# Recommender tower on one core: where four layer-1 halves stand among the pair groups, and layer 2 taken output by output with a split last output

**Trace summary.** One profiled execution on the slowest core, in us unless ns is written; L12 is line 12 of the kernel. 1 busy time (PEld: TensorE's weight loads), 2 busy tenths in 40 slices (PEclk: granted clock), 3 DMA queues, 4 the chain that ended last, 5 costly groups with the idle time before them and its releaser, 6 DMA issues.

```text
span 187.6 us, 4092 instructions
## 1 busy us (share of the span) xinstructions
PE 174.1 (93%) x1766; PEld 59.9 (32%) x1766; DVE 148.9 (79%) x147; ACT 52.9 (28%) x52; POOL 105.8 (56%) x114
## 2 busy tenths in 40 slices
PE   6789788889999999999999999799999997998992
PEld 6434323233332233232323323223323242332340
DVE  1898999989599899899899999768899985770502
ACT  3875596898100201112110111102110111111501
POOL 2687777877877777777777777778600022202000
PEclk9969999999999999999999999999999999999999
DMA  5996130341055970220000010000000000000000
GB/s 153 350 410 254 17 98 14 108 124 19 14 153 102 330 285 14 73 106 18 13 15 14 14 17 11 14 18 12 3 0 0 3 0 0 5 0 0 3 0 0
DMA packets 7786, 13.07 MB, mean 70 GB/s; under 512 B 2164, under 2 KB 4728, under 8 KB 7768
## 3 DMA queue, kind: packets, MB, share of 16 engines
q1 hardware_dynamic: 4552, 11.15, 17.2%
q0 software_dynamic: 3072, 1.58, 4.8%
q10 hardware_dynamic: 144, 0.08, 0.3%
HBM read 12.67 MB, written 0.00 MB: 68 GB/s over the span
## 4 chain that ended last, share of the span: by engine, by line
PE 84%; ACT 8%; DVE 3%; DMA 2%; issue 2%; DVEq 0%; ACTq 0%
PE ps_t L679 27%; PE ps_z L693 27%; PE ps_x L727 9%; PE ps_x L642 7%; PE ps_t L738 4%; PE ps_t L673 3%; ACT hot_act L508 3%; ACT hot_act L510 3%; DMA ids<-ids_oh 2%; PE ps_t L713 2%; PE ps_x L654 2%; PE ps_z L642 1%; PE ps_t L706 1%; DVE hot_dve L556 1%; PE ps_t L642 1%
## 5 line engine op out<-in xcount | busy, mean ns | idle before, releaser
L596 DVE TENSOR_TENSOR prod<-ps_t,xt 128x1024 f32<-128x1024 f32 x100 | 116.7, 1218 | 18.3 <-PE ps_t L679 15.6
L485 POOL DMA_INDIRECT emb<-tbl,idx x96 | 94.5, 985 | 32.8 <-issue 29.0
L679 PE MATMUL ps_t<-xt,w_sb 32*128 32x512 f32 x360 | 54.3, 640 | 0.0
L693 PE MATMUL ps_z<-prod,ones 128*32 128x512 f32 x400 | 53.3, 605 | 0.0
L493 POOL TENSOR_TENSOR late_z<-late_z,tbl_oh 128x512 f32<-128x512 f32 x8 | 10.2, 1289 | 30.6 <-ACT tbl_oh L537 30.6
L727 PE MATMUL ps_x<-late_z,late_w 128*32 128x256 f32 x320 | 22.6, 379 | 2.0 <-ACT tbl_oh L537 2.0
L679 PEld LDWEIGHTS ps_t<-xt,w_sb 32*128 32x128 f32 x360 | 16.6, 183 | 22.5 <-issue 15.0
L556 DVE TENSOR_SCALAR hot_dve<-ids,ramp 128x2048 bf16<-128x2048 int16 x26 | 18.6, 763 | 3.7 <-DMA ids<-ids_oh 3.7
L693 PEld LDWEIGHTS ps_z<-prod,ones 128*32 128x32 f32 x400 | 7.9, 108 | 38.2 <-DVE prod L596 22.1
L727 PEld LDWEIGHTS ps_x<-late_z,late_w 128*32 128x32 f32 x320 | 10.3, 110 | 20.9 <-issue 19.0
L508 ACT ACTIVATE hot_act<-ids,neg_ramp 128x2048 bf16<-128x2048 int16 x8 | 15.9, 1992 | 2.7 <-DMA ids<-ids_oh 2.7
(11 more groups left out here) (64 smaller groups left out, 92.1 us busy)
## 6 DMA issues: line engine op xcount, KB each, us to landing
ids<-ids_oh SPq DMA_DIRECT2D x4, 512.0 KB, 7.0
emb<-tbl,idx POOLq DMA_INDIRECT x96, 2.3
late_w<-w SPq DMA_DIRECT2D x1, 1280.0 KB, 8.4
tbl_oh<-small_tables SPq DMA_DIRECT2D x2, 512.0 KB, 8.0
w_sb<-w_pairs SPq DMA_DIRECT2D x1, 704.0 KB
tbl_oh<-small_tables SPq DMA_DIRECT2D x1, 640.0 KB, 11.3
w_sb<-w_pairs SPq DMA_DIRECT2D x1, 640.0 KB
w_sb<-w_pairs SPq DMA_DIRECT2D x1, 576.0 KB, 4.5
```

What stands on the lines that cost most here:

```text
L485: nc.gpsimd.indirect_dma_start(emb[:, n % E_RING, t, u * D:(u + 1) * D], None, tables[field], bass.IndirectOffsetOnAxis(ap=idx[:, at:at + ...
L596: nc.vector.tensor_tensor(prod[:, g % PROD_RING, :].rearrange("p (i b) -> p i b", i=2), ps_t[PAIR[g]][:, :].rearrange("p (i b) -> p i b", ...
L679: last = nc.tensor.matmul(o, w_sb[s * D:(s + 1) * D, at:at + P], xt[s * D:(s + 1) * D, kk, :], start=True, stop=True)
L693: last = nc.tensor.matmul(ps_z[q * D:(q + 1) * D, :], ones[:, v * D:(v + 1) * D], prod[:, t // 2 % PROD_RING, t % 2 * B:(t % 2 + 1) * B], ...
```

**Old kernel.**

| what | value |
|---|---|
| median of three runs | 189.72 us |
| the profiled execution's own time | 189.45 us |
| its span | 187.6 us |
| PE busy | 174.1 us (93%) |
| DVE busy | 148.9 us (79%) |
| POOL busy | 105.8 us (56%) |
| ACT busy | 52.9 us (28%) |

**Computes.**

```
e = stack([tbl_f[ids[:, f]] for f in range(40)], axis=1)      # 512 x 40 x 32
z[b, p] = sum_de e[b, i_p, d] * M_p[d, e'] * e[b, j_p, e']     # 512 x 780
h = concatenate([z, dense_ctx], axis=1)                       # 512 x 796
h = maximum(h @ W_top1 + b_top1, 0)                           # 512 x 512
h = maximum(h @ W_top2 + b_top2, 0)                           # 512 x 256
y = h @ W_top3                                                # 512 x 1
```

**Patch.** Two numbers in the second and one in the third list of `EARLY` become smaller by two. With the list written out: the last half of the sum (m=1, chunks 2 and 3) moves from behind burst 31 to behind burst 30; the third half of the sum (m=2, chunks 2 and 3) from behind burst 33 to behind burst 32; and the last half of the sum (m=1, chunks 4 and 5) from behind burst 44 to behind burst 43. Layer 2 first makes output 0 in 512 columns, then output 1 in two parts of 256 columns, the second of them in another bank (`ps_late[0]`). DVE makes the first part's relu, ACT the second's. The output matmuls wait for each part where they use it.

```diff
-         ((2, 3), (51, 53, 57, 59, 63, 65, 65, 67, 67, 69, 71, 71, 73, 73, 75, 75)),
-         ((4, 5), (83, 85, 89, 89, 91, 91, 91, 93, 93, 93, 95, 95, 97, 97, 99, 99))]
+         ((2, 3), (51, 53, 57, 59, 63, 65, 65, 65, 67, 69, 69, 71, 73, 73, 75, 75)),
+         ((4, 5), (83, 85, 89, 89, 91, 91, 91, 91, 93, 93, 95, 95, 97, 97, 99, 99))]
...
+        assert M2 == 2
+        L2_PARTS = [(0, slice(0, B), ps_h2[0]), (1, slice(0, B // 2), ps_h2[1]), (1, slice(B // 2, B), ps_late[0])]
...
+            act.wait_ge(h2_made, 3)
+            _, cols, bank = L2_PARTS[2]
+            nc.scalar.activation(h2[:, 1, cols], bank[:, cols], ACT.Relu, bias=b2_sb[:, 1:2]).then_inc(h2_act, 1)
...
             dve.wait_ge(h2_made, 2)
-            nc.vector.tensor_scalar(h2[:, 1, :], ps_h2[1], b2_sb[:, 1:2], 0.0,
+            _, cols, bank = L2_PARTS[1]
+            nc.vector.tensor_scalar(h2[:, 1, cols], bank[:, cols], b2_sb[:, 1:2], 0.0,
                                     ALU.add, ALU.max).then_inc(h2_dve, 1)
...
-            for c in range(M1):
-                pe.wait_ge(h1_act, c + 1)
-                for m in range(M2):
-                    last = nc.tensor.matmul(ps_h2[m], w2_sb[:, c, m * P:(m + 1) * P], h1[:, c, :],
+            for n, (m, cols, bank) in enumerate(L2_PARTS):
+                for c in range(M1):
+                    if n == 0:
+                        pe.wait_ge(h1_act, c + 1)
+                    last = nc.tensor.matmul(bank[:, cols], w2_sb[:, c, m * P:(m + 1) * P], h1[:, c, cols],
                                             start=(c == 0), stop=(c == M1 - 1))
-                    if c == M1 - 1:
-                        last.then_inc(h2_made, 1)
+                last.then_inc(h2_made, 1)
 
             pe.wait_ge(h2_act, 1)
-            pe.wait_ge(h2_dve, 1)
             for c in range(M2):
                 for q in range(Y_TILES):
+                    if (c, q) == (1, 0):
+                        pe.wait_ge(h2_dve, 1)
+                    if (c, q) == (1, Y_TILES // 2):
+                        pe.wait_ge(h2_act, 2)
                     last = nc.tensor.matmul(ps_z[q * D:q * D + 1, 0:YB], w3_sb[:, c:c + 1], h2[:, c, q * YB:(q + 1) * YB],
                                             start=(c == 0), stop=(c == M2 - 1), tile_position=(0, q * D))
```

**Estimate beforehand.** TensorE bounds the kernel (busy 174.1 of 187.6 us), except two layer-1 stalls behind ACT and the tail. -2.38 - 0.59 = -2.97 us gives 186.48, plus 0.27 for the median 186.75, said as 186.8; 8-in-10 range 186.3 to 187.6.

**Effect.** The edit saved 1.6% of the run time.

The kernel after takes 186.6 us (median of six runs, 186.53 to 186.92), the kernel before 189.8 us (six runs, 189.59 to 190.2). The medians differ by 3.2 us; the ratio on record is 0.984, 95% interval 0.9829 to 0.985, so 2.85 to 3.25 us less. The forecast was 186.8 us, 2.97 less. The profiled executions differ by 2.92 us (189.45 and 186.53), their spans by 2.9 (187.6 and 184.7).

A forecast was written before the change was run, and what follows sets the result against it.

The forecast's parts named there:

- The halves: Layer 1: moving halves removes two TensorE stalls behind ACT's move of `ps_x`, 1.19 us each; -2.38 us, between -1.8 and -2.4.
- the waits' 2.0 us: Layer 1: TensorE's L727 waited for ACT's L537 twice, 1.0 us each; less 0.2 for DVE, the -1.8 bound.
- DVE at a one-half unit's pace: Layer-1 units with one half: DVE's products keep TensorE's pace with 0.07 us to spare; costs nothing, at worst 0.2 us.
- (a) The stream of layer 2: Layer 2: 24 records take as long as 16, weight loads hidden; zero, with 3.0 us on top as upper bound.
- (b) The input: Layer 2, output 0: needs `h1` blocks every 0.86 us, relus come in time with about 1 us to spare; nothing.
- (c) The last relu: Tail: ACT's relu of 256 columns takes 0.47 us, starting 0.04 after TensorE; -0.36 us, between -0.48 and -0.14.
- (d) The output matmuls: Tail: only 4 of 16 records stand behind ACT's last relu, 0.39 us instead of 0.62; -0.23, between 0 and -0.35.
- the hand-over: Tail: from DVE's relu end to the first output matmul behind it, 0.14 us, left as it is.
- the tail: Layer 2, last relu and output matmuls together: -0.36 - 0.23 = -0.59 us, between -0.1 and -0.8.
- POOL: Last transposes: POOL's last lookup lands at 131.5 us, transposes come at 134.27; 2.8 us to spare, no wait.

The follow-up runs named there:

- the halves alone: Kernel before with only the new lists of layer-1 halves, layer 2 as it was: 187.42 us against 189.70, ratio 0.9878.
- the burst experiment: Kernel before with the two sums' last halves put ahead of their own unit's burst, next sum's first half behind it: 188.13 us against 189.70.
- One stall: Kernel before with only the second list of EARLY changed (halves behind bursts 30 to 33): 188.49 us against 189.70, ratio 0.9937.
- the tail alone: Kernel after with its two changed lists as before, keeping the new layer 2 and output: 189.02 us against 189.70, ratio 0.9966.

**Why the prediction was right, point by point.**

**The halves (forecast -2.38).** Measured 2.28 alone, 2.37 in the trace. Pricing a stall by equal stretches of work and not by the waits' 2.0 us was needed: 2.0 lies just outside the interval of the halves alone (2.05 to 2.58), and the burst experiment shows the refill of 0.21 us as a cost of its own. One stall gave 1.21 us (1.19 forecast), so they add up. DVE at a one-half unit's pace took nothing back: the groups stay at 1.07 us.

**(a) The stream of layer 2 (forecast 0).** 24 records in 7.08 us, as 16 before. In the timeline of the kernel after, the last fifteen weight loads of the 256-column records, and the relus of the two halves:

```profile
177.75 3.21 PEld L747 LDWEIGHTS ps_t<-prod,late_w 128*128 128x128 f32 x15 [0.24 <-issue]
...
179.75 0.48 DVE L614 TENSOR_SCALAR prod<-ps_t,vec_sb 128x256 f32<-128x256 f32 x1 [4.65 <-PE ps_t L747]
181.41 0.47 ACT L552 ACTIVATE prod<-ps_t,vec_sb 128x256 f32<-128x256 f32 x1 [2.77 <-PE ps_t L747]
```

Fifteen loads in 3.21 us, so (3.21 - 0.19) / 14 = 0.216 a step, the stream's own. The Trainium skill's line in "TensorE: Matmul & The Clock Gate" (packing, The mechanism), that a load overlaps only a matmul of another row group, does not hold in these runs; they go with the page's other account, of loads pulled ahead into a background buffer.

**(b) The input.** Layer 2 started 3.64 us after the late part, as before, and has no wait inside.

**(c) The last relu (forecast -0.36).** ACT took 0.47 us for 256 columns and began 0.04 behind the last record. (The written 0.69 - 0.21 is 0.48; the term does not hang on it.)

**(d) The output matmuls (forecast -0.23).** 0.66 became 0.41 in the chain, -0.25; the experiment with all of them behind the wait gives 0.23. Here is the one term left out: the hand-over, taken as unchanged at 0.14, became 0.05 (181.41 + 0.47 = 181.88 to 181.93). So the tail gave 0.68, not 0.59. With it the forecast's sum would have been 3.06; the medians differ by 3.2.

**POOL.** No wait appeared at the last transposes, and 2.7 us were to spare, where 2.8 were forecast, but that near match is luck. The landing was counted from the end of the lookup; the chain of the kernel after counts it from the start (89.49 + 2.43 = 91.92, and the transposes begin at 92.05), which gives 0.94 us more room. And POOL did not keep the pace of the profile before: its last lookup began at 129.45 instead of 128.26. By the same count the block-7 transposes had 91.81 - (88.24 + 2.3) = 1.3 us of room in the profile before, and I did not look at them. In the ten profiles that have all lookups of block 7 and are not of the kernel before, the last of them begins 83.8 to 84.0 us after the first; in the profile before it is 82.5. That one execution was the exception, and it hid a wait that the kernel before very likely has in its ordinary runs: the tail alone, with the same order of work up to there, has it. It touched no term, as all the saved time lies behind these transposes. Of a change that saves time ahead of 92 us the forecast would have counted too much; that is argued from the wait and not tried.

**What to carry to other kernels.**

Where one bank serves sum after sum, look in the written order for a last part standing directly ahead of a next first part, and price it by an equal stretch without it: here 1.19 us for a wait of 1.0. Ready work between the two shortens it by nearly its own length (0.87 us for a burst of 1.00), and to be rid of the refill the wait must go wholly. Before saving time in front of a point that needs another engine's product, look when that product comes, in more than one execution: in the one profiled here the lookups were 1.25 us ahead of those in the kernel after and TensorE 0.9 us behind, and no wait was to be seen.

**What the runs showed of the hardware that I had not expected.**

- 128x128 float32 weight loads of 0.19 us never showed in the streams of layer 2, even where the matmuls stepped by 0.11 us.
- A hand-over between engines took from 0.04 to 0.14 us, and the order in which waits are written goes with it. In the kernel before, DVE's last relu began 0.11 us behind TensorE and TensorE 0.14 behind DVE; both have two waits ahead, and the one that came last is the one written second. For DVE the chain shows that wait as an instruction of its own:

```profile
183.52 0.03 issue
183.55 0.02 DVEq L605
183.57 0.05 issue
```

With a single wait it was 0.04 (TensorE to ACT) and 0.05 (ACT to TensorE). The number of waits alone is not the reason: where the output matmuls wait for all there are two again, the one that came last is written first, and it was 0.04. Nor is it the engines: from ACT to TensorE it was 0.14 ahead of the late part of layer 1 (170.51 in the chain above), where the wait for ACT is the second of two. The order fits all of these; it was not tried by itself.
- One execution in which the granted clock fell to 0.50 for some 2 us near the start was no slower than the others: 189.45 us, where the six runs took 189.59 to 190.2. TensorE's 0.91 us went where the others wait about 1 us at block 7. Had its lookups not come 1.25 us earlier, it would have waited there too, for about 0.2 us; what made them earlier is open.
